# Six weight loads at the start of a graph transformer layer, issued by two engines instead of one

## What was changed

wq part 1 and wk parts 0 and 2 are issued by ScalarE on its own queue, as the first thing ScalarE does, ahead of the load of its function table. SyncE issues wq parts 0 and 2 and wk part 1, between the first x and the columns of the biases as before. The bytes, the buffers, the semaphores and what waits for them are unchanged.

```diff
+        def load_columns(engine, w_raw, w_dram, loaded, c):
+            engine.dma_start(w_raw[:, :, chunk(c)], w_dram.rearrange("p (k n) -> p k n", k=kd)[:, :, chunk(c)]).then_inc(
+                loaded[c], 16)
+
...
             sp.dma_start(xT_raw[:], xT_in[0]).then_inc(xT_loaded, 16)
-            for w_raw, w_dram, loaded in ((wq_raw, wq, wq_loaded), (wk_raw, wk, wk_loaded)):
-                for c in range(kd):
-                    sp.dma_start(w_raw[:, :, chunk(c)], w_dram.rearrange("p (k n) -> p k n", k=kd)[:, :, chunk(c)]).then_inc(
-                        loaded[c], 16)
+            load_columns(sp, wq_raw, wq, wq_loaded, 0)
+            load_columns(sp, wq_raw, wq, wq_loaded, 2)
+            load_columns(sp, wk_raw, wk, wk_loaded, 1)
             sp.dma_start(cols_s[:], cols).then_inc(cols_loaded, 16)
...
+            load_columns(act, wq_raw, wq, wq_loaded, 1)
+            load_columns(act, wk_raw, wk, wk_loaded, 0)
+            load_columns(act, wk_raw, wk, wk_loaded, 2)
             act.preload_act_table(ACT.Exp)
             run_slots(slot_program)
```

## What the kernel has to compute

```python
# x: (128, 128, 384) float32, attn_bias = adj: (128, 128, 128), 8 heads, d_ff 1536
q = split_heads(x @ wq + bq)
k = split_heads(x @ wk + bk)
v = split_heads(x @ wv + bv)
scores = jnp.einsum('bhqd,bhkd->bhqk', q, k) * scaling
scores = scores + attn_bias[:, None, :, :]
attn = jax.nn.softmax(scores, axis=-1)
ctx = jnp.einsum('bhij,bhjd->bhid', attn, v)
ctx = ctx.transpose(0, 2, 1, 3).reshape(b, n, d)
attn_out = ctx @ wo + bo
x = _rmsnorm(x + attn_out, alpha1, gamma1)
ff = jax.nn.silu(x @ w1 + b1) @ w2 + b2
x = _rmsnorm(x + ff, alpha2, gamma2)
# outside the layer: x = _layernorm(x_in + layer(x_in, adj, ...))
```

## Baseline

| | before |
|---|---|
| median of 2 runs | 374.84 us (374.04 to 375.65) |
| the profiled execution | 374.85 us |
| its span on the slowest core | 373.1 us |
| TensorE matmul busy | 359.1 us, 96% |
| VectorE busy | 260.8 us, 70% |
| ScalarE busy | 211.2 us, 57% |
| DMA engines, mean rate | 103 GB/s |
| wq parts, median from issue to landing | 6.7 us |
| wk parts, median from issue to landing | 6.7 us |

### Its profile

How to read it: one execution, slowest core, us unless ns; L and a number is a source line. 1 busy time by engine, 2 the same in 40 slices (tenths; PEclk the granted TensorE clock), 3 DMA queues, 4 the chain that set the end, 5 groups by cost and what they waited for, 6 DMA issues and landing times.

```text
span 373.1 us, 7795 instructions; the slowest of 8 cores (371.0 to 373.1 us)
## 1 busy us (share of the span) xinstructions
PE 359.1 (96%) x3087; PEld 348.4 (93%) x3087; DVE 260.8 (70%) x445; ACT 211.2 (57%) x576; POOL 119.6 (32%) x139
## 2 busy tenths in 40 slices
PE   5999989999999999999999999999999999999991
PEld 3999888999999999999999999999999999999991
DVE  1769888594399826995389934999359974755724
ACT  3747796973458534773539535584347821834620
POOL 1001736732613144201622215125021452422502
PEclk9999999999999999999999999999999999999998
DMA  6969448338004480145502562041621560110201
GB/s 157 239 177 285 107 108 267 98 53 243 19 2 114 102 235 4 59 79 204 112 2 65 120 212 59 1 114 30 219 49 44 165 148 2 43 44 0 86 0 42
DMA packets 27092, 38.33 MB, mean 103 GB/s; under 512 B 2864, under 2 KB 23472, under 8 KB 27056
## 3 DMA queue, kind: packets, MB, share of 16 engines
q1 hardware_dynamic: 27056, 37.83, 37.7%
HBM read 25.24 MB, written 9.44 MB: 93 GB/s over the span
## 4 chain that ended last, share of the span: by engine, by line
PE 91%; DVE 3%; ACT 3%; DMA 2%; issue 0%; SPq 0%; POOL 0%; POOLq 0%; ACTq 0%
PE ps_work L562 29%; PE ps_rows L799 27%; PE ps_scores L562 9%; PE ps_rows L562 7%; PE ps_rows L745 6%; PE ps_scores L661 3%; PE ps_work L624 2%; DMA wq_s_raw<-in_wq 2%; PE ps_scores L685 2%; PE ps_work L628 2%; PE ps_scores L606 1%; ACT probs L920 1%; PE ps_work L576 1%; PE ps_scores L745 1%; DVE neg_max L1139 1%; DVE probs L1136 1%
## 5 line engine op out<-in xcount | busy, mean ns | idle before, releaser
L1214 DVE TENSOR_TENSOR h_lo<-h_raw,h_hi 128x512 fp32r<-128x512 f32 x48 | 37.1, 783 | 46.6 <-ACT h_hi L978 46.5
L799 PE MATMUL ps_rows<-w_s_hi,h_lo 128*128 128x384 f32 x192 | 65.3, 340 | 0.1
L799 PE MATMUL ps_rows<-w_s_hi,h_hi 128*128 128x384 f32 x192 | 64.6, 337 | 0.0
L799 PE MATMUL ps_rows<-w_s_lo,h_hi 128*128 128x384 f32 x192 | 64.6, 336 | 0.0
L562 PE MATMUL ps_work<-x1T_lo,w_s_hi 128*128 128x256 f32 x228 | 64.4, 283 | 0.0
L562 PE MATMUL ps_work<-x1T_hi,w_s_lo 128*128 128x256 f32 x228 | 64.3, 282 | 0.0
L562 PE MATMUL ps_work<-x1T_hi,w_s_hi 128*128 128x256 f32 x228 | 64.1, 281 | 0.0
L920 ACT ACTIVATE probs<-probs,neg_max 128x128 f32<-128x128 f32 x128 | 49.6, 392 | 21.3 <-DVE neg_max L1139 21.3
L973 ACT ACTIVATE h_raw<-ps_work,cols_s 128x256 f32<-128x256 f32 x76 | 31.8, 470 | 51.4 <-PE ps_work L562 49.0
L562 PEld LDWEIGHTS ps_work<-x1T_hi,w_s_hi 128*128 128x128 f32 x228 | 43.2, 189 | 0.0
L562 PEld LDWEIGHTS ps_work<-x1T_hi,w_s_lo 128*128 128x128 f32 x228 | 42.9, 188 | 0.0
(11 more groups left out here) (197 smaller groups left out, 946.4 us busy)
## 6 DMA issues: line engine op xcount, KB each, us to landing
probs_blocks<-probs SPq DMA_DIRECT2D x12, 512.0 KB, 3.8
probs<-probs_blocks SPq DMA_DIRECT2D x48, 128.0 KB, 4.1
w_s_raw<-in_w SPq DMA_DIRECT2D x6, 768.0 KB, 10.9
x_in<-in_x SPq DMA_DIRECT2D x8, 384.0 KB, 3.4
x_last<-in_x SPq DMA_DIRECT2D x8, 384.0 KB, 3.2
xT_raw<-in_xT SPq DMA_DIRECT2D x7, 384.0 KB, 3.6
qk_last<-qk_flat SPq DMA_DIRECT2D x42, 64.0 KB, 2.4
out<-y SPq DMA_DIRECT2D x7, 384.0 KB, 2.8
```

The source lines that it names most:

```text
L799: mm = pe.matmul(ps_rows[b][:, 0:d], h[sta][:, m % H_RING, at:at + P], w2_s[mov][:, 2 * m + j], start=(m == 0 and j == 0 and i == 0), stop ...
L1214: dve.tensor_tensor(h[LO][:, m % H_RING], h_raw[:, m % H_RING], h[HI][:, m % H_RING].bitcast(F32), ALU.subtract).then_inc(h_lo[m], 1)
```

## A guess before measuring

The prediction took TensorE, busy 96% of the span, as the bound. 1.7 us of idle time and perhaps 0.2 us, against 0.3 to 0.5 us, were summed to 1.3 us; end 1.2 us earlier, 373.6 us, range 372.2 to 375.2.

## Timing with the edit

Change in run time: +0.72%.

| | before | after |
|---|---|---|
| median of the runs | 375.16 us (10 runs) | 377.88 us (11 runs) |
| ratio to before | | 1.0072, 95% interval 1.0058 to 1.0085 |
| span of the profiled run, slowest core | 373.1 us | 376.1 us |
| spans of the eight cores | 371.0 to 373.1 us | 372.1 to 376.1 us |

The changed kernel is 2.7 us slower; the forecast was 373.6 us, with a range of 372.2 to 375.2. Executions in which cores of a die ran at a lower mean clock and took some per cent longer, as one of the kernel before did too, are left out of the ratios; this took three of the four executions of one experiment (22 warm-up matmuls).

What follows compares the result with a forecast made beforehand.

Steps and rivals of the forecast that it cites:

- With two queues, the second part is issued earlier and lands earlier.: First 15 us: wq's second part issued about 1.2 us earlier, all later loads 2 us earlier; hoped to land by 7 us.
- x and the first part share the engines and may land 0.3 to 0.5 us later.: Kernel start: counted against the gain, x and wq's first part sharing DMA engines with ScalarE's loads, 0.3 to 0.5 us.
- The low DMA share of 0.35 and 0.48 at 4 to 6 us: At 4 to 6 us: DMA engines not full, 68 and 100 GB/s against 290 to 355 GB/s with large rows.
- The five columns left run without a gap: the 1.7 us goes.: Before 9.21 us: TensorE's 1.7 us idle ahead of wq's second part vanishes if that part lands by 7 us.
- Perhaps 0.2 us more through the earlier issue of the first part.: Kernel start: a further gain of perhaps 0.2 us from issuing wq's first part earlier.
- the sum: Head of the TensorE chain: terms summed to 1.3 us, with the end of the kernel 1.2 us earlier.
- A way to a slower run: Kernel start: x delayed or ScalarE's issues and table load past 4.35 us, second part no sooner; costs 1 us, 375.8 us.

## Afterwards

### Why the prediction was wrong

**Main cause.** TensorE multiplies x by six parts of wq and wk, one column of nine matmuls after another, and can start only when the first part of wq has landed. The change makes this first part land 2.9 us later on the slowest core (rounded by ScalarE at 8.43 us, before at 5.53; 1.8 us later on average over the cores), because the rows of ScalarE's queue share the DMA engines with it: from 3 to 8 us a core moved 1,748 packets before and 1,825 after, but only 836 of the latter were those of SyncE's queue, where the first part stands. TensorE then idles for 3.58 us ahead of its first column, where it idled for 0.94 before, its granted clock falls from 2.4 to 1.2 GHz until about 15 us, and the projections that follow run at half speed with nothing left to wait for. With all loads left as changed and 24 instead of 15 warm-up matmuls to bridge the idle time, the clock held and the kernel took 375.15 us instead of 377.88 (ratio to before 1.0015 instead of 1.0072). Of the 3.46 us by which the projections of the second group of graphs start later on the slowest core, 2.61 are the clock (36 matmuls in 7.17 us, against 4.56 with the clock held); the other 0.85 are the late start.

**"With two queues, the second part is issued earlier and lands earlier."** True, and useless: it landed 4.4 us after its issue at 0.73, ahead of the first part, whose column comes first. With the two parts swapped between the queues the kernel took 375.15 us, level with before, and on the slowest core the second part was the late one, at 8.25 us.

**"x and the first part share the engines and may land 0.3 to 0.5 us later."** This is the term that failed. x was rounded 0.2 us later on average, and 0.2 us earlier on the slowest core; the first part was 2.9 us later there. The low DMA share of 0.35 and 0.48 at 4 to 6 us was read as room that a second queue could fill for nothing. It was the share of one of the emptiest cores, and though the second queue did move more there from 4 to 6 us (157 GB/s, before 84), it took from the first: from 3 to 5 us SyncE's queue, where the first part stands, moved 324 packets, where it had moved 546, and from 5 to 7 us 258 instead of 587. The Trainium skill states in "DMA: Bandwidth & Descriptors", section "Issuing engines are not separate DMA queues", that transfers issued by different engines run on the same 16 DMA engines and interleave. The trace agrees: both queues' packets move side by side in these stretches. With only two wk parts moved to ScalarE the first part was late too (rounded at 7.77 us on the slowest core, 1.1 us later than before on average) and the kernel took 377.56 us.

**"The five columns left run without a gap: the 1.7 us goes."** They did run without a gap, but from 9.10 us instead of from 9.21, with all six columns still to do instead of five. A gap that moves from between two columns to before the first is not a gap saved.

**"Perhaps 0.2 us more through the earlier issue of the first part."** The first part is issued at 1.17 us in both kernels, right behind x, so this term had nothing to stand on. Nor does the sum come out as written: 1.7 plus 0.2 less 0.3 to 0.5 is 1.4 to 1.6 us, not 1.3. Neither slip matters beside the 2.9 us.

**The clock.** The sum priced every matmul as if the clock could not change, since it read 1.00 throughout the kernel before; this cost stood in it at nothing, and came to 2.61 us. A way to a slower run was named (the small rows and not the queue are slow, so that everything starts later), but priced at 1 us, 375.8 us, without the clock. That price is nearer to what was left with the clock held (0.6 us by the ratio) than to the change (2.7 us).

**Where the cost needs both.** The kernel before with 7 warm-up matmuls ran its first columns at half speed too (36 matmuls in 7.13 us) and took only 375.28 us, because its first part was there at 5.6 us and the slow matmuls filled waits for the other parts. Late loads alone cost 0.6 us by the ratio and half speed alone 0.5, neither clear of zero; together they cost 2.7.

What stays open: why the small rows move at only 140 GB/s from 5 to 7 us on the slowest core and, still all under 2 KB, at 243 from 7 to 8, and why the first part lands anywhere between about 6.5 and 8.5 us on different cores of the same run.

### What to carry to other kernels

At a start that waits for loads, the quantity to guard is when the first operand lands, not when the last one does: here loads put on another engine's queue took their share from the one at the head of the line, although the DMA engines looked half idle. When a change may lengthen TensorE's idle time at the start, price the clock as well as the wait, and check how far the warm-up matmuls reach. Look at all cores, both when you read room out of a profile and when you judge the result: two of the eight showed no loss at all, and the slowest one sets the time.

### What the runs showed of the hardware

- No length of idle time tells alone whether the clock falls. In the changed kernel 2.33 us (core 4) were followed by a granted clock of 0.50; with 24 warm-ups 2.11 us were not. With only wk parts on ScalarE's queue, one core fell to 0.50 after 1.48 us of idle time ahead of the first column and another after 0.68 ahead of the first and 1.18 ahead of the second, while the slowest core of the kernel before kept 1.00 after 0.94 and 1.70. So something besides these gaps counts; the run with 24 warm-ups suggests that it is what TensorE did earlier. The Trainium skill's "TensorE: Matmul & The Clock Gate", section "Loop structure matters more than you think", names a long wait for a DMA between matmuls as what makes TensorE run cold; the trace agrees, with 3.58 us of waiting for one load ahead of the fall on the slowest core.
- In the run with 7 warm-ups the clock column read 1.00 while three 128x256 matmuls took 0.98 us and then 0.84, where 0.59 and 0.52 are the durations at full speed. At the start of a kernel the duration of a matmul tells the level, the column does not.
- Seven of the warm-up matmuls more than 15 did not end seven times 0.32 us later: the first ones start 0.32 us apart, later ones closer together, from a moment that differs between cores (22 of them took 5.92 us on one core and 6.48 on another, 15 took 4.41).
